# Graph attention with layer norm on one core: order of U2 and V's low part, and of the splits during set-up

### What is the reference?

```python
output = einsum('bni,io->bno', x, weight)
q, k   = einsum('bni,io->bno', x, wq), einsum('bni,io->bno', x, wk)
alpha  = einsum('bno,bmo->bnm', q, k)
alpha  = maximum(alpha, 0) * (adj != 0)
alpha  = softmax(alpha, axis=1)
x      = layernorm(x + einsum('bnm,bmo->bno', alpha, output))
# x: 128 x 128 x 512 fp32, adj: 128 x 128 x 128 int32, each weight 512 x 512 fp32
```

### What does the change do?

It reorders; no operation is added or taken away. In VectorE's `half`, the sums U2 of V and of Y stand ahead of V's low part where k is even, and behind it, as before, where k is odd. In the set-up ScalarE no longer waits for all splits of M and W before it starts on pairs 2 and 3, and it interleaves x's, M's and W's high parts in another order. VectorE does A11's split of M ahead of most low parts of x, and the S4 low parts of x for pairs 0 and 1 come later; GpSimd starts the differences of W only once the first difference of M is made.

```diff
-        M_NTH = {k: n + 1 for n, k in enumerate((A11, S1, S2, A12, S3, S4, A22))}
+        M_NTH = {k: n + 1 for n, k in enumerate((A11, S1, S2, S3, A12, A22, S4))}
...
# ScalarE, set-up
             x_hi_s123(0, 0)
+            wqk_hi(3)
+            x_hi_a11(0, 1)
             x_hi_a2(0, 0)
-            wqk_hi(3)
             x_hi_s4(0, 0)
-            x_hi_a11(0, 1)
-            x_hi_s123(0, 1)
-            x_hi_a2(0, 1)
-            x_hi_s4(0, 1)
             copy_m(0)
             copy_m(1)
             m_hi_raw(A11, 1, 1, 2)
+            x_hi_s123(0, 1)
             copy_m(2)
             copy_m(3)
             m_hi_sum(S1, 1)
             m_hi_sum(S2, 2)
-            m_hi_raw(A12, 2, 1, 4)
             y_s1_copy(0, 0)
-            m_hi_sum(S3, 3)
-            m_hi_raw(S4, 2, 2, 4)
-            m_hi_sum(A22, 4)
-
             act.wait_ge(w_loaded, 16)
             nc.scalar.copy(wy_hi[:, A11, :, P:P + HALF], block_of(w_raw, 1, 1)).then_inc(w_hi_done, 1)
+            m_hi_sum(S3, 3)
+            x_hi_a2(0, 1)
+            m_hi_raw(A12, 2, 1, 4)
+            m_hi_sum(A22, 4)
+            x_hi_s4(0, 1)
+            m_hi_raw(S4, 2, 2, 4)
+
             nc.scalar.copy(wy_hi[:, A12, :, P:P + HALF], block_of(w_raw, 2, 1)).then_inc(w_hi_done, 1)
             nc.scalar.copy(wr_hi[:, S4 - S2, :, :], block_of(w_raw, 2, 2)).then_inc(w_hi_done, 1)
+            y_c11(0, 0)
             act.wait_ge(wt_done, 4)
             nc.scalar.copy(wr_hi[:, 0:2, :, :], wt[:, 2:4, :, :]).then_inc(wt_hi_done, 1)
-            y_c11(0, 0)
+            y_s1_copy(0, 1)
             nc.scalar.copy(wy_hi[:, A22:S2, :, P:P + HALF], wt[:, 0:2, :, :]).then_inc(wt_hi_done, 1)
-            y_s1_copy(0, 1)
-
-            act.wait_ge(m_split, M_PARTS)
-            act.wait_ge(w_split, W_PARTS)
-            act.wait_ge(wt_split, WT_PARTS)
             x_hi_a11(0, 2)
             x_hi_s123(0, 2)
             y_hi_first_slot(0, 0)
...
# VectorE, half(r, k)
-                if there(r, k - 1):
+                if k % 2 == 1 and there(r, k - 1):
                     v_rest_low(r, k - 1)
                 if there(r, k):
                     v_u2_add(r, k)
                 if there(r, k + 2):
                     y_u2_add(r, k + 2)
+                if k % 2 == 0 and there(r, k - 1):
+                    v_rest_low(r, k - 1)
...
# VectorE, set-up
             x_lo_part(0, 1, A11, A12, 1, x_lo_a)
-            x_lo_part(0, 0, A12, S1, 3, x_lo_a)
-            x_lo_part(0, 0, S4, S4 + 1, 4, x_lo_s)
-            x_lo_part(0, 1, S1, S4, 2, x_lo_s)
             dve.wait_ge(m_copied, 2)
             m_sum(m_t1, m_block(1, 2), block_of(m_raw, 1, 1))
             m_lo_of(A11, m_block(1, 1))
+            x_lo_part(0, 0, A12, S1, 3, x_lo_a)
+            x_lo_part(0, 1, S1, S4, 2, x_lo_s)
             dve.wait_ge(m_copied, 4)
             dve.wait_ge(mt_done, 1)
             m_sum(m_t2, m_block(2, 2), mt[:, m_t1, :, :])
...
             m_lo_of(S2, mt[:, m_t2, :, :])
             dve.wait_ge(mt_done, 2)
             m_sum(m_t4, m_block(2, 1), mt[:, m_t2, :, :])
+            x_lo_part(0, 0, S4, S4 + 1, 4, x_lo_s)
+            m_lo_of(S3, mt[:, m_t3, :, :])
+            y_u2_add(0, 0)
             x_lo_part(0, 1, A12, S1, 3, x_lo_a)
             m_lo_of(A12, m_block(2, 1))
-            m_lo_of(S3, mt[:, m_t3, :, :])
-            y_u2_add(0, 0)
+            y_u3_c22(0, 0)
+            m_lo_of(A22, mt[:, m_t4, :, :])
             x_lo_part(0, 1, S4, S4 + 1, 4, x_lo_s)
             m_lo_of(S4, m_block(2, 2))
-            m_lo_of(A22, mt[:, m_t4, :, :])
-            y_u3_c22(0, 0)
             y_c11_low(0, 0)
             y_c21_add(0, 0)
             y_c12_add(0, 0)
+            y_u2_add(0, 1)
             cols = slice(P, P + HALF)
             dve.wait_ge(w_hi_done, 2)
             low(wy_lo[:, A11, :, cols], block_of(w_raw, 1, 1), wy_hi[:, A11, :, cols]).then_inc(w_split, 1)
+            y_u3_c22(0, 1)
             low(wy_lo[:, A12, :, cols], block_of(w_raw, 2, 1), wy_hi[:, A12, :, cols]).then_inc(w_split, 1)
-            y_u2_add(0, 1)
-            y_u3_c22(0, 1)
...
             y_diff(0, 1)
-            y_lo_d_c21(0, 1)
             x_lo_part(0, 3, A11, A12, 1, x_lo_a)
             y_c12_add(0, 1)
+            y_lo_d_c21(0, 1)
...
# GpSimd, set-up
             pool.wait_ge(w_loaded, 16)
+            pool.wait_ge(mt_done, 1)
             nc.gpsimd.tensor_tensor(wt[:, 1, :, :], block_of(w_raw, 1, 2), block_of(w_raw, 1, 1), ALU.subtract
                                     ).then_inc(wt_done, 1)
```

### What did one profiled run look like?

How to read it: one execution, slowest core, us unless ns; L and a number is a source line. 1 busy time by engine, 2 the same in 40 slices (tenths; PEclk the granted TensorE clock), 3 DMA queues, 4 the chain that set the end, 5 groups by cost and what they waited for, 6 DMA issues and landing times.

```text
span 886.6 us, 20059 instructions
## 1 busy us (share of the span) xinstructions
PE 847.9 (96%) x5824; PEld 813.9 (92%) x5824; DVE 741.6 (84%) x1819; ACT 635.8 (72%) x1659; POOL 667.3 (75%) x714
## 2 busy tenths in 40 slices
PE   7669999999999999999999999999999999999994
PEld 4669999999999999999999999999999999999993
DVE  6858888898888889888888988888888888889874
ACT  5536777777777777777777777777777777777666
POOL 6767887787788778778877877887787788777531
PEclk9879999999999999999999999999999999999998
DMA  5132343433434343334434333443433444343223
GB/s 198 45 108 76 133 155 114 149 124 119 131 135 154 110 151 124 117 123 144 154 107 153 124 114 126 144 154 106 153 124 112 134 138 154 106 155 126 82 81 118
DMA packets 54586, 112.52 MB, mean 127 GB/s; under 512 B 4257, under 2 KB 12449, under 8 KB 54433
## 3 DMA queue, kind: packets, MB, share of 16 engines
q1 hardware_dynamic: 54272, 111.69, 38.1%
q10 hardware_dynamic: 288, 0.52, 0.2%
HBM read 78.64 MB, written 33.55 MB: 127 GB/s over the span
## 4 chain that ended last, share of the span: by engine, by line
PE 73%; DVE 16%; issue 5%; ACT 3%; DMA 1%; POOL 1%; DVEq 0%; SPq 0%; POOLq 0%; ACTq 0%
PE banks L238 63%; PE banks L364 10%; DVE yt L722 3%; DVE v_lo L677 3%; DVE vt L680 2%; DVE yt L680 2%; DVE xo_lo L677 2%; ACT wy_hi L465 1%; DVE neg_max L786 1%; DMA wkt_raw<-in_wkt 1%; DVE masked L680 0%; DVE wy_lo L677 0%; DMA raw<-in_xt 0%; POOL xo_lo L952 0%; DVE masked L761 0%
## 5 line engine op out<-in xcount | busy, mean ns | idle before, releaser
L238 PE MATMUL banks<-xo_hi,m_hi 128*128 128x256 f32 x896 | 254.0, 283 | 9.7 <-DVE m_lo L677 5.5
L238 PE MATMUL banks<-xo_hi,m_lo 128*128 128x256 f32 x896 | 253.1, 283 | 0.0
L238 PE MATMUL banks<-xo_lo,m_hi 128*128 128x256 f32 x896 | 253.1, 283 | 0.0
L952 POOL TENSOR_TENSOR xo_lo<-raw,xo_hi 128x768 fp32r<-128x768 f32 (+1 forms) x124 | 183.3, 1479 | 2.0 <-ACT xo_hi L409 2.0
L238 PEld LDWEIGHTS banks<-xo_hi,m_hi 128*128 128x128 f32 x896 | 170.4, 190 | 13.1 <-issue 6.3
L238 PE MATMUL banks<-wy_hi,xo_hi 128*128 128x384 f32 x512 | 174.2, 340 | 7.8 <-POOL wy_lo L952 5.2
L952 POOL TENSOR_TENSOR wy_lo<-yt,wy_hi 128x384 fp32r<-128x384 f32 (+2 forms) x96 | 104.6, 1090 | 98.3 <-ACT wy_hi L470 70.6
L238 PE MATMUL banks<-wy_hi,xo_lo 128*128 128x384 f32 x512 | 174.0, 340 | 0.0
L238 PE MATMUL banks<-wy_lo,xo_hi 128*128 128x384 f32 x512 | 173.2, 338 | 0.0
L238 PEld LDWEIGHTS banks<-xo_lo,m_hi 128*128 128x128 f32 x896 | 170.2, 190 | 0.0
L238 PEld LDWEIGHTS banks<-xo_hi,m_lo 128*128 128x128 f32 x896 | 170.1, 190 | 0.0
(11 more groups left out here) (99 smaller groups left out, 1943.8 us busy)
## 6 DMA issues: line engine op xcount, KB each, us to landing
raw<-in_xt SPq DMA_DIRECT2D x64, 512.0 KB, 3.3
x_in<-in_x SPq DMA_DIRECT2D x64, 512.0 KB, 4.1
out_y<-x_in SPq DMA_DIRECT2D x63, 512.0 KB, 3.0
adj_in<-in_adjt SPq DMA_DIRECT2D x64, 128.0 KB, 2.1
wqt_raw<-in_wqt SPq DMA_DIRECT2D x4, 256.0 KB, 5.5
w_raw<-in_w SPq DMA_DIRECT2D x1, 1024.0 KB, 9.8
wkt_raw<-in_wkt ACTq DMA_DIRECT2D x2, 256.0 KB, 4.6
wkt_raw<-in_wkt SPq DMA_DIRECT2D x2, 256.0 KB, 7.4
```

Source lines behind the costliest of these rows:

```text
L238: last = nc.tensor.matmul(to, lt[:, c, :], rt[:, c, :], start=opens and c == n == 0, stop=c == 1 and n == 2, skip_group_check=not opens)
L952: return nc.gpsimd.tensor_tensor(lo, whole, hi.bitcast(F32), ALU.subtract)
```

### How long did it take before?

| what | value |
|---|---|
| time, median of 3 runs | 888.24 us (888.17 to 888.32) |
| the profiled execution's own time / its span | 888.39 us / 886.6 us |
| busy share of the span: TensorE matmul, VectorE, GpSimd, ScalarE | 96%, 84%, 75%, 72% |
| mean granted TensorE clock | 0.984 of full speed |
| TensorE's waits from 0 to 80 us, longest first | 4.2 and 1.2 for low parts of M; 5.2 (ends at 58.98) for GpSimd's low part of Y's C12; 2.6 for Y's C11 low part; 2.4 for a sum of Y; 1.8 for a low part of x; 1.3 for the zeros; 0.7 for a low part of wk |
| VectorE from 16.27 to 22.21 us | four low parts of x, 5.94 us together, ahead of any split of M |
| VectorE from 22.13 to 27.39 us | M's differences, 0.68 us each, and low parts, 0.67 or 1.14 us each |
| ScalarE from 33.8 to 40.23 us | idle 6.43 us behind the splits of W |
| load of x's quarters, issue to landing (median) | 3.3 us |

### What was expected?

TensorE, busy 96% of the span, was taken as the bound, so only its waits could go: 888.24 - 6.5 (rounds) - 0.4 (set-up) = 881.3 us, with a range of 877.8 to 883.7 us.

### Did it help?

The edit hardly moved the run time (+0.25%).

The kernel got slower: 891.22 us, median of 12 runs, against 888.73 us for the kernel before in the same series, a ratio of 1.0025 with a 95% interval of 1.0017 to 1.0033. The forecast was 881.3 us.

A forecast was written before the change was run, and what follows sets the result against it.

The forecast's parts named there:

- strongest way to a slower time: Set-up and rounds: GpSimd's chain 6 us late without regained idle time, another VectorE wait exposed; about 894 us, slower 0.03.
- the late load: Set-up: pair 2's x lands at 29 to 30 us instead of 23.3, starting GpSimd's sums about 6 us later.
- TensorE's 29 waits: Rounds: waits for V's U2, 6.7 us together; U2 ending 0.80 us earlier should make nearly all vanish.
- 6.5 us are won: Rounds: gain from U2 ahead of V's low part, which the attention matmuls want only some 3.5 us on.
- regained idle times: Set-up: GpSimd's chain wins back 2.04, 2.25 and 2.05 us of idle time spent on ScalarE, 6.3 us.
- net -0.4 us: Set-up: regained idle time against the late load, net -0.4 us, uncertain by about 3 us either way.
- The third idle time: Set-up: GpSimd's 2.05 us idle on ScalarE, claimed won back as part of the 6.3 us.
- A11 of Y: Set-up: TensorE product able to start about 4 us earlier, the gain running into the last wait, for GpSimd.

### Why was the prediction wrong?

The main cause of the outcome: the set-up became about 2.6 us slower because the load of pair 2's x was issued at 27.6 instead of 20.4 us, and the order in the rounds, which was to repay that and more, gave next to nothing. The set-up's changes alone took 891.13 us against 888.5 us for the kernel before; the order in the rounds alone took 887.96 us (ratio 0.9984 to 1.0002). The kernel with both took 891.22 us, and 888.16 us once that load was made early again. The prediction had named this outcome as its strongest way to a slower time (the wait in the rounds only moves, and the late load is not made good by idle time won back), with 894 us and a chance of 0.03; it had the ways right and weighed them too lightly.

1. *V's U2 is ready 0.8 us earlier, so TensorE's 29 waits for it vanish.* That was right: none of these waits is listed between 100 and 860 us of the trace after.

2. *So 6.5 us are won, since V's low part is wanted only by the attention, some 3.5 us later.* This is the step that failed. It asked when V's low part itself is wanted, and not what stands behind it in VectorE's queue. There stand the reciprocal and the softmax's low part, which the same attention matmuls need, and in between comes Y's U2, which must wait for a copy by ScalarE. VectorE idled 0.51 us there and did 0.95 us of low part afterwards; the reciprocal came 3.33 instead of 2.56 us after the row maximum. The softmax's low part itself ended 4.93 instead of 4.66 us after it, so 0.5 of the 0.77 us came back: it took 0.61 us where it had taken 1.17, as it began 0.20 us before the end of a GpSimd operation together with which it had begun before (point 6 has more such pairs):

```profile
447.95 0.74 POOL L952 TENSOR_TENSOR xo_lo<-raw,xo_hi 128x256 fp32r<-128x256 f32 x1
```

```profile
476.96 0.73 POOL L950 TENSOR_TENSOR xo_lo<-raw,xo_hi 128x256 fp32r<-128x256 f32 x1
```

TensorE, no longer held up at S3, was ready for the attention 4.79 instead of 5.28 us after the row maximum. In the kernel before, the softmax's low part ended at 449.10 and the attention began at 449.72 us: a slack of 0.62 us, against which 0.27 us of later low part and 0.49 us of earlier arrival should have been held. The attention then began 0.14 us behind the end of the low part (478.24 and 478.10). TensorE's loss, taken from the starts of its matmuls (what lies between two of them beyond their pitch without a wait), went from 0.96 to 0.87 us a round.

3. That V's low part behind Y's U2 is the cause, and not V's U2 ahead of the low part, was shown by putting V's low part between the two sums. V's U2 is then as early as in the change, and the low part fills the time in which the copy is made. That took 879.89 us against 888.5, and a round of 51.11 instead of 51.76 us; TensorE lost 0.33 us a round by starts. Of the 0.54 us a round between that order and the change, 0.31 us lie at the attention, as in point 2, and 0.23 us at S1 of V and the Y product behind it, whose wait no run took apart. The idea behind the change was sound; one place of one instruction cost it.

4. *The waits in the rounds are worth 6.5 us, nearly all of the 6.7 us listed.* That term was too small. A listed wait of 0.22 us cost TensorE 0.48 us from start to start, which is how the order of point 3 could win 8.6 us.

5. *In the set-up, the late load costs GpSimd about 6 us and its regained idle times give back 6.3 us, net -0.4 us.* The mechanism was right, and the late load, estimated at 29 to 30 us, landed at 30.8. The term that was mis-sized is the idle time: of 2.04 + 2.25 + 2.05 us, 2.04 and 1.57 us came back, 3.6 us in all, against a start of GpSimd's sums that is 7.05 us later. GpSimd's operations and one more load took about 1.1 us less between, so TensorE's last wait ended 2.34 us later (61.32 against 58.98). A term was missing as well: the change lets GpSimd's differences of W wait for M's first difference, and they began 2.66 us later (19.49 against 16.83); the load, which came later still, hid that here. With the two low parts that hold up the load put back ahead of M's differences, the changed kernel took 888.16 us, as long as the kernel before.

6. The third idle time did not come back, because GpSimd itself holds up what it then waits for. In the trace after, VectorE's difference of Y runs beside GpSimd's low part of x:

```profile
45.63 2.02 POOL L950 TENSOR_TENSOR xo_lo<-raw,xo_hi 128x768 fp32r<-128x768 f32 x1
```

```profile
46.34 1.59 DVE L718 TENSOR_TENSOR yt<-yt 128x256 f32<-128x256 f32 x1
```

The difference, on 256 elements, took 1.59 us and ended 0.28 us behind GpSimd's operation; ScalarE then made the high parts for which GpSimd stood idle 2.05 us. In the rounds of the same trace the same difference, begun 0.23 us before a GpSimd operation ended, took 0.51 us:

```profile
132.88 0.84 POOL L958 TENSOR_TENSOR raw<-raw 128x256 f32<-128x256 f32 x1
```

```profile
133.49 0.51 DVE L718 TENSOR_TENSOR yt<-yt 128x256 f32<-128x256 f32 x1
```

All 32 of these differences in that trace, of 0.51 to 1.59 us, ended 0.28 us behind the GpSimd operation beside which they began, and so did the 32 of the kernel before. The Trainium skill, in "SBUF — State Buffer", section "SBUF: two separate sides", says that a VectorE instruction with two SBUF inputs and a GpSimd instruction, where the latter reads SBUF, exclude each other on a shared pair of ports for the whole instruction; these rows agree. No run here moved the two of the set-up apart; from 1.59 and 0.28 us I estimate that it would shorten the idle time by up to 1.3 us.

7. A11 of Y did start earlier, at 20.14 instead of 23.55 us, and as predicted it was worth nothing; but it was lost already at the next product, and not only at the wait for GpSimd: S2 waited for its low part of M until 26.75 us, against 26.41 before.

### What carries over to other kernels?

When an instruction is moved down an in-order queue, look at everything that it now stands in front of, and at what the instructions that moved ahead of it wait for: filler that covered a wait becomes delay behind that wait. Hold the new times against the slack of every consumer, also of one whose wait is not listed today. In a set-up, the last reader of a buffer sets when the buffer's next load starts; an operation that only frees a buffer can be the one that belongs first.

### What did the runs show of the hardware?

A short wait of TensorE costs more than its listed idle time: 0.22 us were listed where the starts of the matmuls show 0.48 us, 0.38 us ahead of the first matmul and 0.10 us behind it. Waits of 0.38 us by starts were not listed at all. Starts against starts and the period of a round agreed on the price (0.63 and 0.65 us a round for the order that won 8.6 us); the list of waits did not.

VectorE's operations on two SBUF inputs can last as long as the GpSimd operation that runs beside them: the same difference of 256 elements took from 0.51 to 1.59 us and always ended 0.28 us behind it. So the time that such an operation took in one order is not its time in another.
